# Group sums of a gated tile by column-tiled matmuls, added in the argument banks

## The edit

The group sums turn round: `ALG` becomes a weight matrix of 32 columns (four groups, the rest zeros), and the gated tile is streamed past it, 512 pixels for each matmul. Four such matmuls write to the four 32-row quarters of one bank, four more to those of a second bank, so that groups come out on partitions. VectorE copies both banks whole to `GS` (two copies of 128 x 512 in place of one of 128 x 128). The sums no longer enter the weight map; eight matmuls with 32 rows of weights (`group_rows`) add them to the argument banks, and the maps' matmuls accumulate on top. The first five of these stand ahead of the wait for the map rows, the other three between the fifth and the sixth map matmul.

```diff
+    rows = np.zeros((4, 32, NG, GC))
+    for g in range(NG):
+        rows[:, g, g, :] = 1
+    c["group_rows"] = rows.reshape(P, P)
...
-        TG = carve(NG * HH)
+        GS = carve(1024).rearrange("p (r x) -> p r x", r=2)
...
-        ALG = carve(P)
+        ALG = carve(GC)
...
             def group_sum(i):                       # VectorE
-                dve.wait_ge(tensor_back.sem, tensor_back.at(i, "gsum1"))
-                if begun(i - 1):
-                    dve.wait_ge(tensor_back.sem, tensor_back.at(i - 1, "wmap"))
-                dve.tensor_copy(TG, bank[4][:, 0:128]).then_inc(vector_back.done("gsum"), 1)
+                for r in range(2):
+                    dve.wait_ge(tensor_back.sem, tensor_back.at(i, f"gsum{r}"))
+                    if r == 0 and begun(i - 1):
+                        dve.wait_ge(tensor_back.sem, tensor_back.at(i - 1, "arg7"))
+                    dve.tensor_copy(GS[:, r, :], bank[4 + r][:, :]).then_inc(vector_back.done(f"gsum{r}"), 1)
...
             def group_sum(i, part):                 # TensorE
...
-                for c in range(16 * part, 16 * part + 16):
-                    ins = mm(bank[4][:, NG * c:NG * c + P], GT[:, c * P:(c + 1) * P], ALG, start=True, stop=True)
+                for j in range(4):
+                    q = 4 * part + j
+                    ins = mm(bank[4 + part][32 * j:32 * j + 32, :], ALG, GT[:, q * 512:(q + 1) * 512], start=True, stop=True)
                 ins.then_inc(tensor_back.done(f"gsum{part}"), 1)

             def weight_map(i):
-                pe.wait_ge(vector_back.sem, vector_back.at(i, "gsum"))
+                pe.wait_ge(vector_back.sem, vector_back.at(i, "gsum1"))
                 for n, (tap, d) in enumerate(SHIFT_PLAN):
...
-                mm(bank[5][:, 0:128], TG, ident[:, :], start=False, stop=True).then_inc(tensor_back.done("wmap"), 1)
+                ins.then_inc(tensor_back.done("wmap"), 1)
...
+            def gate_sums(i, qs):
+                for q in qs:
+                    s = slice(32 * (q % 4), 32 * (q % 4) + 32)
+                    mm(bank[ARG_BANKS[q]][:, :], grows[s, :], GS[s, q // 4, :], start=True, stop=False)
+
+            def maps(qs):
+                for q in qs:
+                    mm(bank[ARG_BANKS[q]][:, :], argw[:, :], ROWS[:, q * 512:(q + 1) * 512], start=False,
+                       stop=True).then_inc(tensor_back.done(f"arg{q}"), 1)
+
             def arguments(i, new):
+                for q in range(4):
+                    argument_bank(i, q, new)
+                gate_sums(i, range(4))
+                for q in range(4, 5):
+                    argument_bank(i, q, new)
+                gate_sums(i, range(4, 5))
                 pe.wait_ge(mapl, 16 * ((1 + PARTS) * (i + 1)))
-                for q in range(8):
...
-                    mm(bank[ARG_BANKS[q]][:, :], argw[:, :], ROWS[:, q * 512:(q + 1) * 512], start=True,
-                       stop=True).then_inc(tensor_back.done(f"arg{q}"), 1)
+                maps(range(5))
+                argument_bank(i, 5, new)
+                argument_bank(i, 6, new)
+                argument_bank(i, 7, new)
+                gate_sums(i, range(5, 8))
+                maps(range(5, 8))
```

More of the change, by code:

```diff
@@ L158, in build @@
         gsel = sb("group_sel", NG)
+        grows = sb("group_rows", P)
         gcols = sb("group_cols", P)
@@ L185, in build @@
         cw = sb("cw", 64)
-        consts = [(ident, "c_ident"), (gones, "c_group_ones"), (gsel, "c_group_sel"), (csel, "c_chan_sel"), (gcols, "c_group_cols"),
+        consts = [(ident, "c_ident"), (gones, "c_group_ones"), (gsel, "c_group_sel"), (csel, "c_chan_sel"), (grows, "c_group_rows"), (gcols, "c_group_cols"),
                   (dft_h, "c_dft_h"), (dft_w, "c_dft_w"),
@@ L332, in build @@
         tensor_back = steps("tensor_back", ["gsum0", "gsum1", "wmap", "fmap"] + [f"arg{q}" for q in range(8)])
-        vector_back = steps("vector_back", ["gsum", "whi", "wrest", "wmid", "wmap", "fhi", "frest", "fmid", "fmap"] + [f"mul{q}" for q in range(4)])
+        vector_back = steps("vector_back", ["gsum0", "gsum1", "whi", "wrest", "wmid", "wmap", "fhi", "frest", "fmid", "fmap"] + [f"mul{q}" for q in range(4)])
         scalar_back = steps("scalar_back", [f"sig{q}" for q in range(8)] + [f"mean{q}" for q in range(4)])
@@ L1426, in taps2 @@
                         if begun(i - 1):
-                            pe.wait_ge(vector_back.sem, vector_back.at(i - 1, ("gsum", "wmap")[k]))
+                            pe.wait_ge(vector_back.sem, vector_back.at(i - 1, ("gsum1", "wmap")[k]))
                     for c in range(n):
@@ L1496, in group_sum @@
                     pe.wait_ge(scalar_taps.sem, scalar_taps.at(i, "t2"))
-                for c in range(16 * part, 16 * part + 16):
-                    ins = mm(bank[4][:, NG * c:NG * c + P], GT[:, c * P:(c + 1) * P], ALG, start=True, stop=True)
+                for j in range(4):
+                    q = 4 * part + j
+                    ins = mm(bank[4 + part][32 * j:32 * j + 32, :], ALG, GT[:, q * 512:(q + 1) * 512], start=True, stop=True)
                 ins.then_inc(tensor_back.done(f"gsum{part}"), 1)
             def weight_map(i):
-                pe.wait_ge(vector_back.sem, vector_back.at(i, "gsum"))
+                pe.wait_ge(vector_back.sem, vector_back.at(i, "gsum1"))
                 for n, (tap, d) in enumerate(SHIFT_PLAN):
-                    mm(bank[5][:, 0:128], TP[:, tap, 1 + d:33 + d, :], shifts[:, n * P:(n + 1) * P],
-                       start=(n == 0), stop=False)
-                mm(bank[5][:, 0:128], TG, ident[:, :], start=False, stop=True).then_inc(tensor_back.done("wmap"), 1)
+                    ins = mm(bank[5][:, 0:128], TP[:, tap, 1 + d:33 + d, :], shifts[:, n * P:(n + 1) * P],
+                       start=(n == 0), stop=(n == len(SHIFT_PLAN) - 1))
+                ins.then_inc(tensor_back.done("wmap"), 1)
             def frequency_map(i):
@@ L1516, in frequency_map, with argument_bank @@
                 ins.then_inc(tensor_back.done("fmap"), 1)
-            def arguments(i, new):
-                pe.wait_ge(mapl, 16 * ((1 + PARTS) * (i + 1)))
-                for q in range(8):
[L1521 to L1532, removed]
-                    mm(bank[ARG_BANKS[q]][:, :], argw[:, :], ROWS[:, q * 512:(q + 1) * 512], start=True,
-                       stop=True).then_inc(tensor_back.done(f"arg{q}"), 1)
+            def argument_bank(i, q, new):
+                if q < 2:
+                    pe.wait_ge(vector_front.sem, vector_front.at(i + 1 if new else i, f"add{6 + q}"))
+                elif q < 4:
+                    pe.wait_ge(scalar_spectrum.sem, scalar_spectrum.at(i, f"w{4 + q}"))
+                elif q < 6:
+                    if new:
+                        pe.wait_ge(scalar_taps.sem, scalar_taps.at(i + 1, f"t{q - 3}"))
+                    else:
+                        pe.wait_ge(vector_back.sem, vector_back.at(i, ("wmap", "gsum1")[q - 4]))
+                else:
+                    pe.wait_ge(scalar_back.sem, scalar_back.at(i, f"sig{q - 6}"))
```

## The computation

```python
gx = x.reshape(bg, cg, h, w)                      # cg = 32 channels of one group
...
gated = gx * sigmoid(xh_g) * sigmoid(transpose(xw_g))
x1 = (gated - mu) / sqrt(var + EPS) * gn_gamma + gn_beta
x2 = einsum('oc,bchw->bohw', w_pw, dw) + b_pw     # dw: depthwise 3x3 convolution of gx
...
fmap = bilinear_resize(abs(rfft2(gx)).mean(-1), h, w)
freq_feat = fmap[:, None] * w_fp.sum(1) + b_fp
s1 = softmax(x1.mean((-2, -1)), -1)
s2 = softmax(x2.mean((-2, -1)), -1)
wts = einsum('bc,bchw->bhw', s1, x2) + einsum('bc,bchw->bhw', s2, x1)
weights = wts[:, None] + freq_feat
return gx * sigmoid(weights)
```

## Baseline

| what | before |
|---|---|
| median of 3 runs | 10124.39 us (10115.46 to 10125.81) |
| span of the profiled execution | 10140.6 us |
| TensorE matmul (PE) busy | 8628.5 us, 85% |
| TensorE weight load (PEld) busy | 6554.3 us, 65% |
| VectorE (DVE) busy | 6818.1 us, 67% |
| ScalarE (ACT) busy | 4898.7 us, 48% |
| GpSimd (POOL) busy | 1761.7 us, 17% |
| chain that ended last, by engine | PE 48%, POOL 16%, DMA 13%, issue 11%, DVE 10% |
| group sum matmuls (L1498), 8192 records | 963.7 us busy, 276 ns each |

### Profiler output for the unedited kernel

How to read it: one execution, slowest core, us unless ns; L and a number is a source line. 1 busy time by engine, 2 the same in 40 slices (tenths; PEclk the granted TensorE clock), 3 DMA queues, 4 the chain that set the end, 5 groups by cost and what they waited for, 6 DMA issues and landing times.

```text
span 10140.6 us, 153877 instructions
## 1 busy us (share of the span) xinstructions
PE 8628.5 (85%) x49030; PEld 6554.3 (65%) x49030; DVE 6818.1 (67%) x10642; ACT 4898.7 (48%) x7143; POOL 1761.7 (17%) x1066
## 2 busy tenths in 40 slices
PE   5777677778999988899988888988888889889988
PEld 3555455346777766666777666776667666677766
DVE  6656665566666766666766666666666666666665
ACT  4333333025555555555555555555555555555555
POOL 0000000122222222222222222222222222222221
PEclk7666666789899999989999999999999999998999
DMA  6334342266666666666666666666666666666665
GB/s 242 148 132 155 147 158 103 62 157 149 148 150 150 154 150 155 153 152 151 152 150 149 149 149 148 149 154 152 150 149 155 148 157 150 149 151 151 150 149 121
DMA packets 1761675, 1507.62 MB, mean 149 GB/s; under 512 B 1611264, under 2 KB 1645152, under 8 KB 1712480
## 3 DMA queue, kind: packets, MB, share of 16 engines
q1 hardware_dynamic: 1761520, 1507.03, 58.8%
q0 software_dynamic: 112, 0.05, 0.0%
HBM read 916.60 MB, written 590.35 MB: 149 GB/s over the span
## 4 chain that ended last, share of the span: by engine, by line
PE 48%; POOL 16%; DMA 13%; issue 11%; DVE 10%; SPq 1%; ACT 1%; DVEq 0%; POOLq 0%; ACTq 0%
PE bank L1454 12%; POOL arena L526 9%; DMA arena<-map_turn 6%; POOL arena L517 6%; DMA map_turn<-arena 6%; PE bank L1477 5%; PE bank L1478 5%; PE bank L1504 4%; PE bank L1533 4%; DVE arena L801 3%; PE bank L1274 3%; PE bank L1487 2%; PE bank L1316 2%; PE bank L1320 2%; PE bank L1306 1%
## 5 line engine op out<-in xcount | busy, mean ns | idle before, releaser
L1454 PE MATMUL bank<-dft_h,arena 128*128 128x128 f32 x8192 | 1339.1, 319 | 8.0 <-ACT arena L655 4.6
L670 ACT ACTIVATE arena<-bank 128x512 f32<-128x512 f32 x1024 | 595.1, 595 | 1553.4 <-PE bank L1478 1386.1
L1454 PEld LDWEIGHTS bank<-dft_h,arena 128*128 128x128 f32 x8192 | 1204.4, 228 | 63.3 <-ACT arena L707 32.6
L1477 PE MATMUL bank<-arena,dft_w 128*128 128x512 f32 x2048 | 1176.6, 658 | 0.0
L517 POOL TENSOR_TENSOR arena<-arena 128x2048 f32<-128x2048 f32 x128 | 585.3, 4573 | 3147.1 <-DVE arena L1004 3147.1
L1004 DVE TENSOR_TENSOR arena<-arena,bank 128x512 f32<-128x512 f32 x1024 | 691.3, 686 | 578.4 <-PE bank L1406 565.9
L1478 PE MATMUL bank<-arena,dft_w 128*128 128x496 f32 x2048 | 1080.1, 610 | 0.0
L1498 PEld LDWEIGHTS bank<-arena 128*128 128x128 f32 x8192 | 945.1, 192 | 57.8 <-issue 57.8
L526 POOL TENSOR_TENSOR arena<-arena 128x1024 f32<-128x1024 f32 (+4 forms) x640 | 972.1, 1519 | 40.1
L1498 PE MATMUL bank<-arena 128*128 128x128 f32 x8192 | 963.7, 276 | 0.0
L1429 PE MATMUL bank<-taps,arena 128*128 128x128 f32 x8192 | 959.0, 278 | 0.9 <-ACT arena L638 0.9
(11 more groups left out here) (237 smaller groups left out, 13470.8 us busy)
## 6 DMA issues: line engine op xcount, KB each, us to landing
arena<-in_x SPq DMA_DIRECT2D x256, 2048.0 KB, 7.7
turn<-arena SPq DMA_DIRECT2D x128, 2048.0 KB, 6.3
arena<-turn SPq DMA_DIRECT2D x256, 1024.0 KB, 12.4
out<-arena SPq DMA_DIRECT2D x512, 512.0 KB, 2.7
arena<-low SPq DMA_DIRECT2D x768, 68.0 KB, 3.1
arena<-map_turn SPq DMA_DIRECT2D x512, 96.0 KB
low<-arena SPq DMA_DIRECT2D x96, 256.0 KB, 2.7
map_turn<-arena SPq DMA_DIRECT2D x256, 96.0 KB, 2.9
```

Of the source, the lines that this page charges most:

```text
L1454: ins = mm(bank[2 + k % 2][:, c * P:(c + 1) * P], G2[:, (4 * k + c) * P:(4 * k + c + 1) * P], dft_h[:, :], start=True, stop=True)
L1477: mm(dst, dft_w[:, 0:P], ah[:, c0:c0 + 16, sign:sign + 32], start=True, stop=False)
```

## A guess before measuring

TensorE's fixed order was taken to wait at the gate for VectorE and GpSimd's folds, so only gains near the maps count: net 0.3 to 0.4 us per tile, times 128, 40 us less: 10,085 us, range 9,930 to 10,260.

## Measured

Slower: a run takes 1.4% more time than it did.

The changed kernel takes 10257.35 us (median of 4 runs, 10249.18 to 10285.69) against 10123.7 us before (median of 4): a ratio of 1.0138, 95% interval 1.012 to 1.0157. It is slower by 1.4%, where the forecast was 10,085 us, 0.4% faster; the time lies just inside the upper end of the stated range, on the other side of the kernel before. The profiled execution's span went from 10140.6 to 10247.4 us.

What follows compares the result with a forecast made beforehand.

Steps and rivals of the forecast that it cites:

- about 1 us less at the maps: At the maps: of some 3.5 us to be had from a full clock, about 1 us per tile kept after costs.
- 0.2 us less ahead of the frequency map: The transposing matmul, 0.39 us, leaves the weight map: about 0.2 us less ahead of the frequency map.
- 0.8 us more for the clock behind the gate: Behind the gate: twice the idle time may lower TensorE's clock over work running without a gap; 0.8 us charged on average.
- The first term: The gain at the maps: about 1 us less per tile, kept after costs.
- the last loss: The charge of 0.8 us per tile on average for a clock that may fall behind the gate.
- The saving of the group sums ends at the gate wait.: TensorE at the next tile's gate matmul: shorter group sums only lengthen its 3.06 us wait; none reaches the end by itself.
- The clock behind the gate may fall, charged at 0.8 us.: Transforms, weight map and channel sum behind the gate: clock stayed 1.00 but may fall with twice the idle time; 0.8 us.
- The idle stretch ahead of the maps filled, the clock should hold, 3.5 us are to be had, of which 1 us remains after 2.2 us of costs.: Five added matmuls fill the 2.01 us map-row wait; half the maps' and following stretch's time, some 3.5 us, is available.
- The three late matmuls at about 1.7 us.: Three added matmuls between the maps cost about 1.7 us per tile.
- Slower by way of matmuls that don't overlap, or of a fallen clock after the gate, at 10,270 us.: Strongest way to slower: eight added matmuls take 6.9 us, or the post-gate clock loses 2 us or more; slower 0.39.
- The forecast was 2.1 us: Four 512-column group-sum matmuls in separate column groups: between 0.86 and 3.4 us, expected about 2.1 us.

## Looking back

### Why the prediction was wrong

The main cause: the three matmuls that add the sums between the fifth and the sixth map matmul. Left out of the changed kernel, its time falls from 10257 to 10022 us (1.74 us of the 63.18 us period), which is 1.2% below the kernel before; put alone into the kernel before, they make it 2.9% slower (2.1 us per tile). They stand where nothing hides them. The map rows have landed, TensorE is the next to be waited for, and what follows (the row transforms and upsampling of the next tile, its sums on VectorE, the column folds on GpSimd, the gate) runs in a chain. With them TensorE is done with the maps 1.15 us later, and by the gate that has grown to 1.81 us, as time at half speed (a granted clock of 0.50) from the first map to the first upsampling goes from 2.94 to 4.42 us. Why the clock falls behind them is open.

The forecast was a sum per tile: about 1 us less at the maps, 0.2 us less ahead of the frequency map, 0.8 us more for the clock behind the gate. Measured, from the kernel before to the changed one: first map to the end of the first upsampling 0.60 us more, from there to the gate 0.29 us more, from the gate to the next first map 0.07 us less. The first term came out with the wrong sign, and the last loss did not reach the end. Point by point:

- *The saving of the group sums ends at the gate wait.* That was right for TensorE: batches fell from 3.82 to 1.07 us, and the gate wait rose from 3.03 to 5.92 us on average. It was wrong that nothing would reach the end. With just half of the sums left out, the kernel before took 10044 us, 0.9% less. The frequency map came later, and its way through DRAM (VectorE's split of it to the first map matmul) was 0.94 us shorter; TensorE was at half speed for 4.38 us in place of 6.88 us from the first map to the first upsampling, and from first map to gate 0.89 us were gained. That the shorter wait ahead of the maps kept the clock up longer is argued from this order.
- *The clock behind the gate may fall, charged at 0.8 us.* It fell: 5.44 us at half speed between gate and weight map, from 2.69 us, about 1.4 us lost; less the transposing matmul that left the weight map, gate to split grew by 0.97 us. The forecast had read one tile whose clock stayed full; 72 of 116 tiles of the kernel before already lost some there. The missing step is that this loss does not reach the end: split to first map shrank by 1.04 us, and the order of landings gives the likely reason: the next tile's rearranged copy lands 21.8 us behind the issue of its store in either kernel, and the first map's store lands only behind it. With the gate wait filled by 22 matmuls whose result nobody reads, the clock behind it stayed full and gate to split fell by 2.0 us, but the maps took 1.7 us longer through DRAM, the clock fell at the maps instead, and the kernel took 10443 us.
- *The idle stretch ahead of the maps filled, the clock should hold, 3.5 us are to be had, of which 1 us remains after 2.2 us of costs.* This is the step that failed. The idle stretch did go (five matmuls in 1.98 us; the wait for the rows went from 2.9 to 0.08 us on average, of which the forecast had read a short one of 2.01 us), and the maps ran near full clock. But half of the time of the maps was not to be had: ScalarE's tanh must first empty the banks that the last maps write (its eighth ended 5.31 us behind the first map before, 5.25 us after), and TensorE stood 0.57 us for it ahead of the late matmuls. And the clock did not hold: behind the maps it was 0.50 for 5.2 us in one tile, and half speed from the first map to the first upsampling fell only from 6.88 to 4.42 us on average. What there was to be had shows with the late matmuls left out: TensorE is done with the maps 0.47 us earlier than before (2.57 in place of 3.04 us behind the first) and with the first upsampling 1.06 us earlier. With them, that upsampling ended 0.60 us later, where the forecast had about 1 us earlier.
- *The three late matmuls at about 1.7 us.* Their records take 1.13 us; with the clock that falls behind them they cost 1.74 us. That the price came out right is luck: it was reckoned as the length of the records, and a third of it is what followed them. What was to pay for it was not there.
- *VectorE's copies* were not named. They delay the gate input by 0.6 us behind GpSimd's last fold, and moving them to ScalarE removed that delay, yet the kernel took 10326 us: a gate to split shorter by 0.35 us met maps that landed 0.49 us later, and from the first map to the first upsampling it took 0.63 us longer.
- *Slower by way of matmuls that don't overlap, or of a fallen clock after the gate, at 10,270 us.* The time is near, by luck; neither is its reason. The eight matmuls take 3.11 us, not 6.9 us, and the fallen clock is given back.

Two runs agree on what the change earns without the late matmuls: the kernel before with half the sums is 0.94 us per tile faster, the changed kernel without them 0.93 us. The late matmuls alone cost the kernel before 2.1 us, the changed kernel 1.74 us, and in the first they ran 2.08 us at a low clock, in the second 1.13 us. What stays open is whether taking the rearranged copy's transfer out of the map's way would turn the saving behind the gate into time; no run did.

### What to carry to other kernels

Ask of every piece that is moved where it stands against the last thing to arrive: with five of the eight added matmuls ahead of the wait for the map rows the changed kernel was 0.93 us per tile faster than before, and the three behind it cost 1.74 us, more than the rest of the change earned. In a loop of several engines, follow a saving or a loss round to the same point of the next tile before it is counted: the clock lost behind the gate was given back in the maps' way through DRAM, and what a filled gate wait won was lost there and at the maps. A saving inside a stretch that takes the same time whatever is changed in it (29 us from the gate to the next first map, in seven traces here) is not to be counted. When a clock is to be won, look first at who sets the pace of the work that it would speed up.

### What the runs showed of the hardware that was not expected

- Four fp32 matmuls of 512 columns in four column groups took 1.07 us, where a single 496-column one takes 0.99 us in its two records: the four overlap almost wholly (1.18 us on average over 158 batches). The forecast was 2.1 us. Five in row groups of 32 took 1.98 us. The Trainium skill's "TensorEngine Tiling (Array Packing)", "Key Properties", says that tiles run in parallel; these rows agree.
- 64 matmul records of 128x4 columns took longer than 64 of 128x128: 10.8 against 7.5 us from the first to the last (mean of 116 tiles, the statistics' matmul between them included), and the granted clock was 0.88 over the first 32 and 0.50 over the second, where it was 1.00 over both batches before, with TensorE busy throughout in both kernels.
- The length of a wait did not tell the clock after it: over waits at the gate of 3.03 us on average, 44 of 116 tiles of the kernel before had no half speed behind the gate and the others did (2.69 us on average over all); and in one tile of the changed kernel the clock was 0.50 behind the maps after waits of only 0.22 and 0.57 us.
- In the kernel before, the store of a 96 KB map took 1.62 us where the 2 MB of a rearranged tile, issued ahead of it, had landed 1.0 to 1.5 us after its issue, and 2.92 us where they landed 2.5 to 3.0 us after; in no tile of seven traces did the map land first.
